# Edge-feature copies issued in the first stage, and the sort's SyncE stream rearranged, in a four-layer graph network on one core

### What does this kernel compute?

```python
edge_index = jnp.stack([src, dst])
x = _layernorm(x + _L0_gnn_ref(x, edge_index, ...))
x = _layernorm(x + _L1_gnn_ref(x, edge_index, edge_attr_8, ...))
x = _layernorm(x + _L2_gnn_ref(x, edge_index, ...))
x = _layernorm(x + _L3_gnn_ref(x, edge_index, edge_weight, edge_attr_50, ...))
```

### What was edited?

The 16 bulk copies move from the sort to ScalarE's stream in the first stage. In the sort, the weights of a turn come in one transfer (two buffers of 16 tiles in place of four buffers of 4 tiles), and ScalarE copies them with one instruction. The tile copies, four groups a turn and 32 groups in a loop behind the turns, become five groups in every turn: 5 x 104 x 4 = 2080 copies. The list of start rows is filled with zeros behind the 1792nd, and the destination has rows to take the surplus.

```diff
@@ Machine
-        self.tile_rec = dram("tile_rec", (TPC, RUN * 4), I32)
+        self.copies = -(-TPC // (STEP * G))
+        self.tile_rec = dram("tile_rec", (self.copies * G * STEP, RUN * 4), I32)
@@ count_windows
+            @block.scalar
+            def _(act):
+                for j in range(CHUNKS):
+                    act.dma_start(m.attr_rows[:, j * m.F:(j + 1) * m.F].rearrange("f (g p) -> f g p", p=P),
+                                  m.args["edge_attr_50"].rearrange("f (g j p) -> f j g p", j=CHUNKS, p=P)[:, j]
+                                  ).then_inc(m.attr_moved, 16)
@@ sort_by_src
-        weight = s.sb("weight", [P, SLOTS, STEP * H])
+        weight = s.sb("weight", [P, 2, CHUNKS * H])
-        row = s.sb("row", [1, m.TPC], I32)
+        row = s.sb("row", [1, m.copies * G * STEP], I32)
@@ sort_by_src, SyncE
-                def turn(g, first):
-                    for b in range(SLOTS):
-                        if not first:
-
-                            sp.wait_ge(weights_ready, (g - 1) * SLOTS + b + 1)
-                        sp.dma_start(weight[:, b],
-                                     m.args["edge_attr_8"][:, bass.ds((g * SLOTS + b) * (STEP * H), STEP * H)]
-                                     ).then_inc(weight_in[b], 16)
-                        copy_tiles(m, sp, row, g * SLOTS + b, copied)
-                sp.dma_start(row[:], m.tile_row.rearrange("t c -> c t")).then_inc(row_in, 16)
+                def turn(g, par, first, last):
+
+                    until(sp, weights_ready, g - 1)
+                    sp.dma_start(weight[:, par], m.args["edge_attr_8"][:, bass.ds(g * (CHUNKS * H), CHUNKS * H)]
+                                 ).then_inc(weight_in[par], 16)
+                    for n in range(m.copies):
+                        copy_tiles(m, sp, row, g * m.copies + n, copied)
+                sp.wait_ge(row_clear, 1)
+                sp.dma_start(row[:, 0:m.TPC], m.tile_row.rearrange("t c -> c t")).then_inc(row_in, 16)
                 sp.wait_ge(row_in, 16)
-                turns(sp, G, turn)
-                if m.TPC > T:
-                    with sp.Fori(T // STEP, m.TPC // STEP) as k:
-                        copy_tiles(m, sp, row, k, copied)
-                sp.wait_ge(copied, 16 * m.TPC)
+                pairs_ahead(sp, G, turn)
+                sp.wait_ge(copied, 16 * STEP * G * m.copies)
@@ sort_by_src, ScalarE
-                act.wait_ge(rec_in, 16)
-                for j in range(CHUNKS):
-                    act.dma_start(m.attr_rows[:, j * G * P:(j + 1) * G * P].rearrange("f (g p) -> f g p", p=P),
-                                  m.args["edge_attr_50"].rearrange("f (g j p) -> f j g p", j=CHUNKS, p=P)[:, j]
-                                  ).then_inc(m.attr_moved, 16)
-
...
-                    for b in range(SLOTS):
-                        act.wait_ge(weight_in[b], (g + 1) * 16)
-                        act.activation(rec_out[:, par, b * STEP:(b + 1) * STEP, 2:SREC].bitcast(F32),
-                                       weight[:, b].rearrange("p (t c) -> p t c", c=H), ACT.Copy
-                                       ).then_inc(weights_ready, 1)
+                    act.wait_ge(weight_in[par], (g - par) * 8 + 16)
+                    act.activation(rec_out[:, par, :, 2:SREC].bitcast(F32),
+                                   weight[:, par].rearrange("p (t c) -> p t c", c=H), ACT.Copy).then_inc(weights_ready, 1)
@@ sort_by_src, VectorE
+                dve.memset(row[:], 0).then_inc(row_clear, 1)
```

More of the change, by code:

```diff
@@ L580, in _ @@
                              allow_slow_non_contiguous=True).then_inc(moved, 16)
-                sp.dma_start(rec[:], m.tile_rec.rearrange("(i p) c -> p i c", p=P)).then_inc(moved, 16)
+                sp.dma_start(rec[:], m.tile_rec[0:TPC, :].rearrange("(i p) c -> p i c", p=P)).then_inc(moved, 16)
                 sp.wait_ge(rows_ready, 1)
@@ L749, in sort_by_src @@
         rec_out = s.sb("rec_out", [P, 2, CHUNKS, SREC], I32)
-        row = s.sb("row", [1, m.TPC], I32)
-        row_in, copied = s.sem("row_in"), s.sem("copied")
+        row = s.sb("row", [1, m.copies * G * STEP], I32)
+        row_clear, row_in, copied = s.sem("row_clear"), s.sem("row_in"), s.sem("copied")
         rec_in, chain, spare, sent = s.sem("rec_in"), s.sem("chain"), s.sem("spare"), s.sems("sent", 2)
-        weight_in = s.sems("weight_in")
+        weight_in = s.sems("weight_in", 2)
         (hots_ready, rows_ready, hiT_ready, hiT_kept, looked_up, counted, next_ready, picked, places_ready,
@@ L788, in turn @@
                 def turn(g, par, first, last):
-                    hold(pool, weights_ready, (g + 1) * SLOTS, spare)
+                    hold(pool, weights_ready, g + 1, spare)
                     hold(pool, places_ready, g + 1, spare)
```

### Where does the old version spend its time?

The page is one execution under the profiler, slowest core; times in us unless marked ns, Lnnn a source line. Parts: engine busy times, 40 slices in busy tenths (PEclk is TensorE's granted clock), DMA queues, the critical chain, the costliest instruction groups (busy, mean ns, idle before and its releaser), DMA issues. The chain is left out here.

```text
span 18172.0 us, 349531 instructions
## 1 busy us (share of the span) xinstructions
PE 11153.0 (61%) x80807; PEld 9488.9 (52%) x80808; DVE 10428.1 (57%) x33932; ACT 3468.1 (19%) x9673; POOL 10301.0 (57%) x10474
## 2 busy tenths in 40 slices
PE   6315555517777666666277777525888861777773
PEld 5214444416666566665266666425666651555553
DVE  9627777724444455555566666566666655555544
ACT  0001111101111111111022222101222221333331
POOL 0017677627777677776066666304777740777770
PEclk9757777655555555555699999758999985888875
DMA  0140000022221233334144444302333332444451
GB/s 8 44 119 8 8 8 8 8 49 37 36 37 36 40 90 90 90 90 83 60 126 125 124 125 125 69 25 63 77 77 77 77 60 57 97 97 97 97 91 30
DMA packets 1430920, 1209.04 MB, mean 67 GB/s; under 512 B 561244, under 2 KB 1282432, under 8 KB 1428998
## 3 DMA queue, kind: packets, MB, share of 16 engines
q0 software_dynamic: 391168, 614.74, 15.6%
q1 hardware_dynamic: 815814, 491.15, 10.8%
q10 hardware_dynamic: 223808, 101.62, 2.0%
HBM read 1119.17 MB, written 133.57 MB: 69 GB/s over the span
## 5 line engine op out<-in xcount | busy, mean ns | idle before, releaser
L1107 POOL DMA_INDIRECT s_rows<-t_xl,s_rec x1760 | 1734.8, 986 | 1549.2 <-DMA s_rec<-src_slots 812.5
L1107 POOL DMA_INDIRECT s_rows<-t_kv,s_rec x1760 | 1717.3, 976 | 1280.8 <-issue 513.3
L2033 POOL DMA_INDIRECT s_rows<-t_h,s_idx x1760 | 1718.6, 976 | 1099.7 <-DMA s_idx<-src_slots 563.8
L793 POOL DMA_INDIRECT rec_by_src<-sort_rec_out,sort_pos_i x1664 | 1713.6, 1030 | 1004.6 <-issue 511.4
L1700 POOL DMA_INDIRECT s_rows<-t_ssrc,s_idx x1760 | 1683.0, 956 | 861.7 <-issue 534.9
L1483 POOL DMA_INDIRECT s_rows<-t_gat,s_rec x1760 | 1729.7, 983 | 601.7 <-issue 535.5
L1385 DVE TENSOR_TENSOR acc<-acc,ps 128x136 f32 (+1 forms) x3520 | 1050.2, 298 | 678.4 <-PE ps L1270 208.7
L1270 PE MATMUL ps<-s_msg,s_sel 128*128 128x136 f32 (+1 forms) x7040 | 1090.8, 299 | 375.7 <-DVE acc L1385 116.8
L1207 PE MATMUL ps<-s_hot,own 128*128 128x128 bf16 x10560 | 1243.5, 231 | 0.0
L861 PE MATMUL ps<-next_rank,sort_hiT 98*128 98x128 f32 x3328 | 623.7, 345 | 946.9 <-ACT sort_hiT L813 945.5
L1270 PEld LDWEIGHTS ps<-s_msg,s_sel 128*128 128x128 f32 x7040 | 919.9, 195 | 487.1 <-issue 297.4
(11 more groups left out here) (402 smaller groups left out, 26324.2 us busy)
## 6 DMA issues: line engine op xcount, KB each, us to landing
s_place<-place_rows SPq DMA_DIRECT2D x2200, 128.0 KB
s_attr<-attr_rows SPq DMA_DIRECT2D x1760, 25.0 KB
s_flags<-flag_rows SPq DMA_DIRECT2D x330, 128.0 KB
attr_rows<-in_edge_attr ACTq DMA_DIRECT2D x16, 2600.0 KB
tile_rec<-rec_rows SPq DMA_DIRECT2D x1792, 2.0 KB
s_rows<-t_ssrc,s_idx POOLq DMA_INDIRECT x1760
s_rows<-t_gat,s_rec POOLq DMA_INDIRECT x1760
s_rows<-t_kv,s_rec POOLq DMA_INDIRECT x1760
```

Of the source, the lines that this page charges most:

```text
L793: pool.indirect_dma_start(out=m.rec_by_src, out_offset=bass.IndirectOffsetOnAxis(ap=pos_i[:, par, t:t + 1], axis=0), in_=rec_out[:, par, t ...
L1107: pool.indirect_dma_start(out=rows[:, i, t, :], out_offset=None, in_=table, in_offset=bass.IndirectOffsetOnAxis(ap=other, axis=0)).then_in ...
L2033: pool.indirect_dma_start(out=rows[:, i, t, :], out_offset=None, in_=m.t_h3, in_offset=bass.IndirectOffsetOnAxis(ap=idx[:, i // SLOTS, (i ...
```

### What were the times without the change?

| what | value |
| --- | --- |
| time, median of 3 | 18135.66 us |
| profiled execution, its time / its span | 18174.12 us / 18172.0 us |
| PE, DVE, ACT, POOL busy, whole span | 61%, 57%, 19%, 57% |
| DVE, PE, POOL busy in the sort, 2500 to 3000 us | 379.96, 259.06, 348.75 us of 500 |
| DVE, PE, POOL busy, 1100 to 1200 us | 0 of 100 us each; DMA engines 61% |
| DVE, PE, POOL busy, 3700 to 3900 us | 10.69, 1.12, 15.31 us of 200 |
| `edge_attr_50` copies | 16, of 2600.0 KB each, issued by ACT |
| tile copies | 1792, of 2.0 KB each, issued by SP |

### What was predicted before the run?

SyncE's instruction stream was taken to bound the sort, ending it 226 + 168 - 312 = 82 us earlier; +30 us in the first stages gave -52, "less 2 or 3" for zero fill: 18087 us, 18015 to 18150 8 times in 10.

### Faster or slower?

The edit hardly moved the run time (-0.23%).

The changed kernel takes 18098.47 us (median of 10 runs, 18083.76 to 18107.46), against 18138.26 us before (median of 10, 18113.04 to 18171.41). The ratio is 0.9977, with a 95% interval of 0.9967 to 0.9986: 40 us less, between 25 and 60.

A forecast was written before the change was run, and what follows sets the result against it.

The forecast's parts named there:

- What sets the sort's length: In the sort: SyncE's instruction stream sets its length, 23.5 us a turn before, while ScalarE and GpSimd wait for its weights.
- The pause at the start of the sort: SyncE's wait for ScalarE's bulk copies, from 1057.5 to 1283.7 us, goes: 226 us gained.
- The loop behind the turns: At the sort's end: the 32 groups behind the turns, 168 of the last 172.65 us, go.
- The turns: In the sort: five groups and one load make a turn 26.5 us, 3.0 more over 104 turns, 312 us.
- the gap ahead of a group: In SyncE's turns: 0.89 us of register loading plus 4.22 us for four copies make a group about 5.11 us.
- a load with its gap: In SyncE's turn: one weights load and the gap beside it take 0.62 us.
- the loop's branch: In SyncE's turn: half a loop turn adds 0.3 us.
- That merging the weights loads buys little: In the sort: one weights load a turn gains little, as the fifth group costs more; SyncE stays its bound.
- The first stages: Bulk copies there delay the barrier some 20 us and record loads beside them about 10 more: +30 us.
- The 2 or 3 us for filling the row list with zeros: The zero fill of the row list enters the forecast's sum with 2 or 3 us.

### Why was the prediction right, and which terms were off?

**What sets the sort's length.** The prediction took the length of SyncE's instruction stream for the length of the sort. That held. In the changed kernel SyncE has no wait from its first weights load in the sort to its last copy, while ScalarE waits 298.7 us of the 500 from 2500 to 3000 us for weights loads that SyncE has not reached. With one group of copies less a turn the turn fell from 26.7 to 21.8 us. The table has the mark, the start of the first load behind the sort, of one profiled execution each, beside the medians. The full change is compared with its own 18138.26 us, the others with 18164.54:

| kernel | mark, us | against before | medians against before |
| --- | --- | --- | --- |
| before | 3876.21 | | |
| full change | 3848.46 | -27.8 | -40 |
| bulk copies moved, nothing else | 3675.31 | -200.9 | -193 |
| new sort stream, nothing else | 4030.20 | +154.0 | +152 |
| full change, but four groups a turn and the loop | 3492.38 | -383.8 | -370 |

**The main cause of the outcome.** Two large effects almost cancel. With the bulk copies alone moved the kernel took 17971.34 us against 18164.54, 193 less, since their issue no longer holds ScalarE, and with it SyncE, for 226 us at the start of the sort. With the new sort stream alone it took 18316.62, 152 more, since a fifth group of tile copies in each of 104 turns lengthens the stream that all wait for. With four groups and the loop put back in the full change, and nothing else, the mark came 356 us earlier. Added up, 193 gained and 152 lost leave 41 us; 40 were measured. SyncE's wait in the kernel before, from 1060 to 3900 us (waited for: us, times, longest):

```profile
SPq L774 <- ACT sort_rec_out L828: 225.8, 1, 225.8
```

**The pause at the start of the sort.** The prediction had SyncE stand 226 us while ScalarE issued the bulk copies, and took that as gained. It was 226, and the whole of it came through.

**The loop behind the turns.** Predicted 168 us gained, and the loop's time did go. But 9.0 us now lie between the end of the last copy's issue and the next stage's first load, where it was 2.6. The instruction that fills them is GpSimd's drain ahead of the barrier, in the kernel before and in the changed one (minimum/median/maximum ns, first and last start in us):

```profile
L764 POOLq DRAIN  x1: 7907/7907/7907, 3724.0 to 3724.0; - x1
```

```profile
L772 POOLq DRAIN  x1: 7907/7907/7907, 3839.5 to 3839.5; - x1
```

It takes 7.9 us in both. Before, GpSimd's last scatter ended at 3722.58 us and the drain lay under the loop of copies; now the last scatter ends at 3838.09, beside the last copy (3839.45), and nothing covers the drain. The prediction had left out these 6.5 us.

**The turns, the term that was mis-sized.** Predicted was 26.5 us a turn, 312 us more over 104 turns. The trace has 2781 us for 104 turns (1058.31 to 3839.45), 26.7 each, where the 104 turns of before took 2446 without the pause: 335 us more. The step that failed is the gap ahead of a group: the 0.89 us between a weights load and its first copy were taken for the gap between two groups, 5.11 us a group, and the trace has 1.0 and 5.22. The gap holds the load of four start rows into registers. Those loads in the turns of the kernel before, in its loop behind the turns, and in the turns of the changed kernel (minimum/median/maximum ns, first and last start in us):

```profile
L385 SPq TENSOR_LOAD <-sort_row x85: 463/467/478, 2501.1 to 2994.9; - x85
```

```profile
L385 SPq TENSOR_LOAD <-sort_row x32: 464/467/477, 3705.7 to 3868.8; - x32
```

```profile
L393 SPq TENSOR_LOAD <-sort_row x93: 465/695/720, 2504.2 to 2997.3; - x93
```

In the changed kernel the register load takes 0.47 us behind a weights load, as before, and 0.70 directly behind a tile copy (means of 70 and 284 between 1300 and 3200 us). Why it takes longer there is open. Over the 416 gaps directly behind a group (four in each of 104 turns) 0.115 us more is 48 us. What the prediction put too high, 0.62 us for a load with its gap (0.55 measured) and 0.3 for the loop's branch (0.23), gave 15 of it back, and the short first and last turns most of the rest. No group of the kernel before stands directly behind another: there is a weights load or a loop branch between. The 5.25 us of its loop come near the 5.22 only because a branch adds there about what the longer register load adds here.

**That merging the weights loads buys little.** This was wrong as it was said, though the sum had its number: three loads fewer a turn at 0.62 us are 193 us over 104 turns. The full change with only the tile copies put back to four groups and the loop stands 183 us ahead of the kernel with the bulk copies alone moved (marks 3492.38 and 3675.31): a turn falls from 23.5 to 21.8 us. Spreading the copies then costs 356 us (3492.38 to 3848.46; 4 of them lie ahead of the sort's first weights load). The 32 groups of the loop are 168 us of work, but a fifth group in all 104 turns makes 104 groups, 72 of them copies that nobody reads. Those 104 turns took 2781 us in place of 2268, 513 us more for the 168.

**The first stages.** Predicted were 20 us at the barrier and 10 for loads beside the bulk traffic. The trace has 243.32 against 223.62, 19.7 us, and 15.4 against 6.3 us for the records, 9.1; of the 28.8 together 25 were left when the sort began. The 2 or 3 us for filling the row list with zeros did not show: from the sort's first load to its first weights load passed 6.5 us in both kernels.

In sum the marks moved by 226 + 168 - 335 - 6.5 - 25 = 27.5 us, where about 50 had been predicted and the medians have 40, with an interval of 25 to 60. So the terms were 22 us too favourable in sum, and the predicted time of 18087 us lies only 11 from the measured 18098.47: that the total came so close is in part luck. No term accounts for the 12 us between the marks and the medians.

### What carries over to other kernels?

Lay out the stream that only issues DMAs like any other engine: its instructions a turn times their spacing is a bound, though no busy time shows it. Here ScalarE's waits were all put down to a small load, and it was the issuer that was late and not the DMA. Work left behind a loop is worth spreading only if the stream has room in its turns and the work divides: here 32 groups over 104 turns meant 104. And a bulk copy like this one, whose issue takes as long as the copy, is issued from a stream that nobody waits for, or in a stage that is at least as long as its issue.

### What was not expected of the hardware?

Issuing a bulk copy holds the issuing stream about as long as the copy takes. Each of the 16 copies has 5200 rows of 512 bytes, and its issue instruction took 15.4 us at the median in the sort and 15.8 in the first stage; the first took 1.4. The 16 took 234 and 239 us, so the place of the stage hardly mattered. In the kernel before the last issue ended at 1267.6 us; the DMA engines stayed 61% busy until 1284 and fell to 11% from there to 1290, so the copies ended some 16 us behind their issue. The page "Perfetto Trace Analysis" of the Trainium skill, section "DMA Instruction — HWDGE (DVE, Sync)", says that such an instruction lasts until all its descriptors are made, and that an engine may start before that, above all if there are more of them than fit the buffer. The traces agree in that the stream is free 15 us later and not at once; the buffer itself is in no row here.

Between two groups of four copies the issuing stream spends 1.0 us, 0.70 of it on reading four start rows from SBUF into registers, beside 4.22 us for issuing the four copies of 2 KB: a fifth of the stream's time moves no byte. The same register load takes 0.47 us where a weights load or a loop branch stands ahead of it.

GpSimd's drain behind its last scatter takes 7.9 us, and the barrier waits for it. It costs nothing only where another engine works longer, as SyncE did in the loop of the kernel before.
